# AdaLN block on one core: the second layer norm's rows are turned by DMA instead of TensorE

## The diff under test

The transposes of `turn_h` leave TensorE. ScalarE writes the normalized rows, now scaled by 2048, and their half-precision image; GpSimd writes the half-precision rest; two DMA transposes turn the two planes; VectorE adds them (`join_rows`), and ScalarE modulates from that sum rather than from PSUM. `turn_attn` and `residual` stand one unit sooner, the statistics one unit sooner and before that unit's rank part, `normalize` two tiles at a time after units 2 and 3 of the first half, and GpSimd's work on the rows before the whole of `kept_lo(b - 1, 1)`. The diff leaves out the declarations of buffers and semaphores.

```diff
@@ -58,6 +58,8 @@
 PLACES = 13
 HALF_AT = {i: 3 * i * P for i in range(TT)}
 PROB_SCALE = 2.0 ** 15
+
+ROW_SCALE = 2.0 ** 11
 
 
 def wait_alone(eng, semaphore, value):
@@ -912,7 +922,7 @@
         def turn_no(b):
 
 
-            return b * 2 * KT if isinstance(b, int) and b < 2 else 2 * 2 * KT + (b - 2) * 3 * KT
+            return b * KT if b < 2 else 2 * KT + (b - 2) * 2 * KT
 
         out_T_free = shared["out_T_free"]
         block = ctx.enter_context(nc.Block())
@@ -932,14 +942,25 @@
                 sp.wait_ge(y_ready, KT * (b + 1))
                 sp.dma_start(out[bass.ds(b, 1)].rearrange("o (t p) d -> p (o t) d", p=P), y_out[:, :, :]).then_inc(stored, 16)
 
+            def turn_rows(b):
+                for s, ready in enumerate((row_hi_ready, row_lo_ready)):
+                    sp.wait_ge(ready, TT * b)
+                    if b > 1:
+                        sp.wait_ge(rows_joined, KT * (b - 1))
+                    sp.dma_start_transpose(row_turned[s][:, :, :], row_half[s][:, :]).then_inc(rows_turned[s], 16)
+
             load(1, after=False)
             for n in range(2):
                 sp.dma_start(stage[n], wd_in[:, n * 1024:(n + 1) * 1024]).then_inc(staged[n], 16)
             load(2)
+            turn_rows(1)
             sp.wait_ge(out_T_free, 16 * (B + 1))
-            for b in range(3, B):
-                load(b)
-                store(b - 3)
+            for b in range(1, B - 1):
+                if b + 2 < B:
+                    load(b + 2)
+                if b >= 2:
+                    store(b - 2)
+                turn_rows(b + 1)
             for b in range(B - 3, B):
                 store(b)
             sp.wait_ge(stored, 16 * B)
@@ -955,26 +976,33 @@
 
             def layernorm_scale(b):
                 wait_alone(pool, stats_ready, b)
-                pool.tensor_scalar(var_eps[:, :], mv[:, :, 1], LN_EPS, 1.0, ALU.add, ALU.mult).then_inc(norm_steps, 1)
+                pool.tensor_scalar(var_eps[:, :], mv[:, :, 1], LN_EPS, ROW_SCALE ** -2, ALU.add, ALU.mult).then_inc(norm_steps, 1)
                 pool.tensor_scalar(neg_mean[:, :], mv[:, :, 0], -1.0, 1.0, ALU.mult, ALU.mult).then_inc(norm_steps, 1)
                 pool.wait_ge(norm_steps, 4 * b - 2)
                 pool.tensor_tensor(rstd[:, :], var_eps[:, :], minus_half[:, :], ALU.pow).then_inc(norm_steps, 1)
                 pool.wait_ge(norm_steps, 4 * b - 1)
                 pool.tensor_tensor(shift[:, :], neg_mean[:, :], rstd[:, :], ALU.mult).then_inc(norm_steps, 1)
 
-            def kept_lo(b, c, units=range(GROUP)):
-                for j in units:
+            def rows_lo(b):
+                if b > 1:
+                    pool.wait_ge(rows_turned[1], 16 * (b - 1))
+                for t in range(TT):
+                    pool.wait_ge(row_hi_ready, TT * (b - 1) + t + 1)
+                    pool.tensor_tensor(row_half[1][:, t * D:(t + 1) * D], x1_hat[:, t, :], row_half[0][:, t * D:(t + 1) * D],
+                                       ALU.subtract).then_inc(row_lo_ready, 1)
+
+            def kept_lo(b, c):
+                for j in range(GROUP):
                     pool.wait_ge(kept_hi, unit_no(b, c, j) + 1)
                     pool.tensor_tensor(kept[c][1][:, j, :], hid[c][:, j, :], kept[c][0][:, j, :].bitcast(F32),
                                        ALU.subtract).then_inc(kept_ready, 1)
 
             def batch(b, first=False, last=False):
-                if not first:
-                    kept_lo(b - 1, 1, range(2))
                 if not last:
                     layernorm_scale(b + 1)
+                    rows_lo(b + 1)
                 if not first:
-                    kept_lo(b - 1, 1, range(2, GROUP))
+                    kept_lo(b - 1, 1)
                 kept_lo(b, 0)
 
             for n in range(2):
@@ -994,19 +1022,25 @@
                     act.wait_ge(staged[n], 16)
                     act.copy(part(n, 0), stage[n]).then_inc(stage_hi, 1)
 
-            def normalize(b):
-
-                act.wait_ge(norm_steps, 4 * b)
-                for t in range(TT):
-                    act.activation(x1_hat[:, t, :], x1[:, bass.ds(b - 1, 1), t, :].rearrange("p o d -> p (o d)"), ACT.Identity,
+            def normalize(b, tiles):
+                if tiles[0] == 0:
+                    act.wait_ge(norm_steps, 4 * b)
+                    if b > 1:
+                        act.wait_ge(row_lo_ready, TT * (b - 1))
+                        act.wait_ge(rows_turned[0], 16 * (b - 1))
+                for t in tiles:
+                    act.activation(x1_hat[:, t, :], x1[:, b - 1, t, :], ACT.Identity,
                                    bias=shift[:, t:t + 1], scale=rstd[:, t:t + 1]).then_inc(x1_normed, 1)
-
-            def modulate(b, turn):
+                for t in tiles:
+                    act.wait_ge(x1_normed, TT * (b - 1) + t + 1)
+                    act.copy(row_half[0][:, t * D:(t + 1) * D], x1_hat[:, t, :]).then_inc(row_hi_ready, 1)
+
+            def modulate(b):
 
                 act.wait_ge(mod_picked, 2 * b)
                 for k in range(KT):
-                    act.wait_ge(turned, turn + k + 1)
-                    act.activation(h2_full[:, k, :], turn_ps[k][:, :], ACT.Identity, bias=mod_ln[:, 2 + k:3 + k],
+                    act.wait_ge(rows_joined, KT * (b - 1) + k + 1)
+                    act.activation(h2_full[:, k, :], h2_full[:, k, :], ACT.Identity, bias=mod_ln[:, 2 + k:3 + k],
                                    scale=mod_ln[:, k:k + 1]).then_inc(h2_full_ready, 1)
 
             def h_hi(b):
@@ -1048,20 +1082,17 @@
                     unit(b, 0, j)
                     if first and j == 1:
                         weight_hi(range(2))
+                    if j >= 2 and not last:
+                        normalize(b + 1, range(2 * j - 4, 2 * j - 2))
                 if not first:
                     kept_his(b - 1, 1)
                 if first:
                     act.wait_ge(down_weights_ready, 2)
                 unit(b, 1, 0)
-                silu_of(b, 1, 1)
+                unit(b, 1, 1)
+                unit(b, 1, 2)
                 if not last:
-                    normalize(b + 1)
-                magnitude(b, 1, 1)
-                if first:
-                    modulate(b + 1, turn_no(b + 1) - KT)
-                unit(b, 1, 2)
-                if not last and not first:
-                    modulate(b + 1, turn_no(b + 1) - KT)
+                    modulate(b + 1)
                 if not last:
                     act.wait_ge(unit_done, unit_no(b, 1, 3) + 1)
                     h_hi(b + 1)
@@ -1110,7 +1141,7 @@
             def pick_mods(b, after=True):
                 if after:
                     dve.wait_ge(h2_full_ready, KT * (b - 1))
-                dve.tensor_copy(mod_ln[:, 0:2], mods[:, 2 * CB:2 * CB + 2, bass.ds(b, 1)].rearrange("p m o -> p (m o)"))\
+                dve.tensor_scalar(mod_ln[:, 0:2], mods[:, 2 * CB:2 * CB + 2, b], 1.0 / ROW_SCALE, None, ALU.mult)\
                    .then_inc(mod_picked, 1)
                 dve.tensor_copy(mod_ln[:, 2:4], mods[:, 2 * SB:2 * SB + 2, bass.ds(b, 1)].rearrange("p m o -> p (m o)"))\
                    .then_inc(mod_picked, 1)
@@ -1120,6 +1151,14 @@
                     dve.wait_ge(h2_hi, KT * (b - 1) + k + 1)
                     dve.tensor_tensor(h2T[1][:, k, :], h2_full[:, k, :], h2T[0][:, k, :].bitcast(F32),
                                       ALU.subtract).then_inc(h2_ready, 1)
+
+            def join_rows(b):
+
+                for s in range(2):
+                    dve.wait_ge(rows_turned[s], 16 * b)
+                for k in range(KT):
+                    dve.tensor_tensor(h2_full[:, k, :].rearrange("p (t n) -> p t n", n=P), row_turned[0][:, k:TT * KT:KT, :],
+                                      row_turned[1][:, k:TT * KT:KT, :], ALU.add).then_inc(rows_joined, 1)
 
             def hidden(b, c, j, reused=True):
 
@@ -1176,25 +1215,23 @@
                 turn = turn_no(b)
                 for j in range(GROUP):
                     hidden(b, 0, j, reused=not first)
-                    if j == 1 and not last:
-                        pick_mods(b + 1, after=not first)
-                    if j == 3 and not first and not last:
+                    if j == 2 and not last:
                         statistics(b + 1)
                     if not first:
                         rank_part(b - 1, 1, j)
                     if j == 0 and y:
                         final(b - 2, turn, stores)
-                    if j == 2 and not last:
+                    if j == 1 and not last:
                         residual(b + 1, turn + (KT if y else 0))
-                if first:
-                    statistics(b + 1)
+                    if j == 3 and not last:
+                        pick_mods(b + 1, after=not first)
                 for j in range(GROUP):
-                    if j == GROUP - 1 and not last and not first:
+                    if j == GROUP - 1 and not last:
                         h_lo(b + 1)
```

(26 more changed lines are left out.)

## The program it belongs to

```python
sa, ca, ga, sb, cb, gb = mod                       # from silu(c) @ wmod, per batch
ga, gb = sign(ga) * max(|ga|, 0.25), sign(gb) * max(|gb|, 0.25)
h = layernorm(x) * (1 + ca) + sa
x = x + ga * attention(h)                          # 16 heads, causal, alibi, softmax
h = layernorm(x) * (1 + cb) + sb                   # x (8, 512, 256)
g = silu(h @ w_gate) * (h @ w_up)                  # (8, 512, 1024)
# of every 4 neighbours in the last axis, the 2 largest in magnitude are kept
x = x + gb * (sparsify_2to4(g) @ w_down)
```

## The kernel as it stood

| | before |
|---|---|
| median of 3 runs | 1595.51 us |
| profiled execution, its own time | 1596.08 us |
| its span in the trace | 1594.2 us |
| PE busy over the span | 1533.7 us (96%) |
| 1390 to 1425 us: PE busy of 35.00 | 34.98 us |
| same: DVE, ACT, POOL busy | 28.16, 19.20, 16.07 us |
| same: granted TensorE clock | 1.00 |
| 56 turns of `xin` by L1238, median of one | 273 ns |
| statistics L1104 (4) and L1107 (4), 1407.70 us | 1.40 and 0.38 us |
| count of wins, L1143 to L1147, from 1403.14 us | to 1405.75 us |
| `keep`, L1153 (4), from 1409.49 us | 2.47 us |
| down-cast of probs to half precision, L448 on ACT, mean | 459 ns |
| `half_lo` L388 on POOL, mean | 1006 ns |
| `turned_hi`, `turned_lo` (DMA transposes), issue to landing | 3.9 and 4.3 us |

### One profiled run, no edit

The page is one execution under the profiler, slowest core; times in us unless marked ns, Lnnn a source line. Parts: engine busy times, 40 slices in busy tenths (PEclk is TensorE's granted clock), DMA queues, the critical chain, the costliest instruction groups (busy, mean ns, idle before and its releaser), DMA issues. The chain is left out here.

```text
span 1594.2 us, 25650 instructions
## 1 busy us (share of the span) xinstructions
PE 1533.7 (96%) x8368; PEld 1338.9 (84%) x8368; DVE 1314.4 (82%) x2808; ACT 1133.3 (71%) x2515; POOL 970.7 (61%) x1220
## 2 busy tenths in 40 slices
PE   5799999999999999999999999999999889999997
PEld 4688888888888888888888888888888667888885
DVE  5788888888888888888888888888888748788876
ACT  4677777778777877877777778777777645555552
POOL 2467766776676667667766666677666734454454
PEclk9899999999999999999999999999999979999998
DMA  6454555545554645565455655455654620111100
GB/s 224 107 92 92 87 117 95 95 86 113 95 97 83 120 86 90 92 124 89 87 113 95 95 91 113 86 87 88 135 94 91 139 93 27 40 40 54 40 14 26
DMA packets 455461, 144.81 MB, mean 91 GB/s; under 512 B 435360, under 2 KB 447648, under 8 KB 455328
## 3 DMA queue, kind: packets, MB, share of 16 engines
q1 hardware_dynamic: 455328, 143.18, 46.3%
HBM read 25.70 MB, written 8.39 MB: 21 GB/s over the span
## 5 line engine op out<-in xcount | busy, mean ns | idle before, releaser
L382 POOL TENSOR_SCALAR probs<-probs,row_inv 128x512 f32<-128x512 f32 (+3 forms) x512 | 265.6, 540 | 407.3 <-DVE row_inv L636 389.0
L388 POOL TENSOR_TENSOR half_lo<-probs,half_hi 128x512 f16<-128x512 f32 (+3 forms) x512 | 499.2, 1006 | 17.8 <-DMA turned_lo<-half_lo 12.9
L480 ACT ACTIVATE probs<-probs,neg_max 128x512 f32<-128x512 f32 (+3 forms) x512 | 285.4, 558 | 267.2 <-DVE neg_max L631 266.5
L631 DVE CUSTOM_DVE_ANT_0 probs<-probs,key_rel 128x512 f32<-128x512 f32 (+3 forms) x512 | 268.6, 543 | 56.3 <-DVE probs L625 1.5
L625 DVE TENSOR_SCALAR probs<-ring 128x512 f32<-128x512 f32 (+1 forms) x384 | 227.5, 593 | 3.8 <-POOL half_lo L388 2.1
L448 ACT CAST half_hi<-probs 128x512 f16<-128x512 f32 (+3 forms) x512 | 208.2, 459 | 5.1 <-POOL probs L382 3.1
L454 ACT ACTIVATE pT_hi<-turned_hi 128x1664 fp32r<-128x1664 f16 x128 | 204.2, 1595 | 2.1 <-DMA turned_hi<-half_hi 2.1
L968 POOL TENSOR_TENSOR kept_lo<-hid,kept_hi 128x512 fp32r<-128x512 f32 x64 | 106.8, 1696 | 149.9 <-ACT kept_hi L1032 149.9
L612 DVE TENSOR_SCALAR pT_lo<-turned_lo 128x1664 fp32r<-128x1664 f16 x128 | 178.8, 1397 | 4.5 <-DMA turned_lo<-half_lo 4.3
L705 PE MATMUL ring<-kT_hi,qT_hi 128*128 128x512 f32 (+3 forms) x512 | 167.3, 327 | 14.0 <-DVE kT_lo L598 13.8
L774 PE MATMUL ring<-pT_lo,v_hi 128*128 128x512 f32 (+3 forms) x512 | 166.5, 325 | 0.0
(11 more groups left out here) (174 smaller groups left out, 4082.4 us busy)
## 6 DMA issues: line engine op xcount, KB each, us to landing
xin<-x SPq DMA_DIRECT2D x9, 512.0 KB, 4.8
out<-y_out SPq DMA_DIRECT2D x8, 512.0 KB, 2.9
attn_T<-out_T SPq DMA_DIRECT2D x7, 512.0 KB, 4.0
x<-x SPq DMA_DIRECT2D x7, 512.0 KB, 4.1
attn_in<-attn_T SPq DMA_DIRECT2D x7, 512.0 KB, 5.1
turned_hi<-half_hi SPq DMA_TRANSPOSE x128, 3.9
turned_lo<-half_lo SPq DMA_TRANSPOSE x128, 4.3
stage_pT<-wqT SPq DMA_DIRECT2D x2, 512.0 KB, 4.7
```

Of the source, the lines that this page charges most:

```text
L382: pool.tensor_scalar(blk, blk, row_inv[:, n:n + 1], PROB_SCALE, ALU.mult, ALU.mult).then_inc(probs_ready, 1)
L388: pool.tensor_tensor(half[1][:, cols], probs[:, AREA[i]:AREA[i] + WIDTH[i]], half[0][:, cols], ALU.subtract).then_inc(half_lo_ready, 1)
L480: act.activation(blk, blk, ACT.Exp, bias=neg_max[:, i:i + 1], scale=-1.0, accum_out=row_sum[:, n:n + 1]).then_inc(exp_done, 1)
L631: dve.tensor_tensor_reduce(blk, blk, key_rel[:, S - WIDTH[i]:S], -SLOPE[h], 3e38, ALU.add, ALU.min, neg_max[:, i:i + 1]).then_inc(max_read ...
```

## On the chip

The edit cost 1.8% of the run time.

The changed kernel takes 1624.28 us (median of 4 runs, 1618.93 to 1629.29) against 1595.4 us before: ratio 1.0185, 95% interval 1.0166 to 1.0204, 1.85% slower. The profiled execution took 1629.29 us, with a span of 1627.5 us; it is the slowest of the four, so differences read from the trace are some 4 us larger than the difference of the medians.

What follows compares the result with a forecast made beforehand. The prediction took TensorE (PE) as the MLP phase's bound: -1.0 + 1.6 + 2.9 = +3.5 us a batch, 17.5 us over five batches, plus 2 for batch 1, the first about even, gave 1615 us, range 1600 to 1630.

Steps and rivals of the forecast that it cites:

- Removing the transposes: TensorE's queue before the last unit's matmuls: eight transposes of turn_h leave, saving 0.8 to 1.0 us a batch.
- The turn of the attention's output: turn_attn, right behind unit 1's down matmuls, waits for VectorE's final: some 1.6 us a batch in five batches.
- The early normalize and GpSimd's rows: ScalarE's normalize between units 2 and 3, then GpSimd's rows_lo, delay kept_lo: TensorE waits some 2.9 us.
- The other engines follow TensorE: Mid MLP phase: TensorE, busy 34.98 of 35.00 us, is the bound; its queue's gains and waits count in full.
- My sum: Per batch: -1.0 + 1.6 + 2.9 = +3.5 us, for five batches 17.5 us; batch 1 adds 2.
- The DMA transposes would land in time: The two DMA transposes of the rows, about 4 us each, land before join_rows asks for them.
- The first batch about even: In the first batch, where TensorE had also waited 2.1 us for the rows, gains and losses about cancel.

## Review

### Why the prediction was right in its direction and short in its size

The forecast was 1615 us, 19.5 us slower than before; measured were 1624.28 us, 28.9 us slower. The main cause of the loss is the work that the DMA way puts on VectorE and ScalarE, inside a loop of dependences over all the engines that now sets the length of a batch: with the transposes back on TensorE, and the new order of everything else kept, the kernel took 1603.5 us, 21 us less. The new order alone costs the other 8 us: with it a batch lasts 37.3 us for 35.5 before, and 1.5 us of that is TensorE's wait for the add of the result, ahead of the turn of the attention's output.

- **Removing the transposes would save about 1 us a batch.** They did leave TensorE, but the saving is not seen: TensorE was no longer what the batch waits for, and stood waiting for 40.2 us in the MLP phase, against 12.2 us before.
- **The turn of the attention's output (`turn_attn`), a unit sooner, would wait 1.6 us for the add of the result.** It waited 1.92 us in each of the five batches that have both turns. With the add put ahead of the rank part, the 9.6 us of waiting went and the kernel took 1616.7 us, 7.5 us less. The mechanism was right; the saving was smaller than the wait, because TensorE then ran into a 0.76 us wait for `hid` behind the early normalize.
- **The early normalize and GpSimd's rows would delay kept_lo by 2.9 us.** The delay is there, mis-sized: TensorE waited 1.75 us a batch, 11.8 us in all. But the step from this wait to the time failed. With kept_hi and kept_lo put ahead of the rows 1.4 us of that wait were left and the kernel still took 1621.1 us; the wait for the rows of the next batch grew from 7.7 to 22.0 us in all. TensorE's waits all together did grow by about the loss, from 12.2 to 40.2 us; what fails is to price one of them by itself, as if its removal left the others as they are.
- **"The other engines follow TensorE."** True before the change, and the step that failed. I never laid VectorE's queue in the second half of a batch out: from 1471.66 to 1487.10 us, the end of `keep`, it shows no idle time, and the adds of the two turned planes stand in it. Without those adds the kernel took 1617.4 us, 6.9 us less, and a batch without a clock drop 39.03 us for 40.2, the 1.2 us of the adds. My sum had nothing for them, and nothing for ScalarE's casts, 0.6 us twice a batch.
- **The DMA transposes would land in time.** They did: the second ended at 1473.80 us, and VectorE came to add at 1478.29 us. They took 3.1 to 3.3 us from issue to landing. I find no cost of the DMA's latency here; what surrounds it costs.
- **The first batch about even.** It wasn't: TensorE waited up to 3.7 us for `hid` and 3.5 us for `hT_lo` there; the first matmul of batch 1 came at 1320.15 us, 2.5 us later than the 1317.67 of before.
- **TensorE's clock, left out of the sum.** In the batches that last 41.8 us the granted clock fell to half. Busy times of the changed kernel by stretch (length, PE, PEld, DVE, ACT, POOL, then granted clock, DMA share, GB/s):

```profile
1451.00:1452.00 1.00, 0.00 (x0) 0.00 (x0) 1.00 (x2) 0.00 (x0) 1.00 (x1) 1.00 0.00 0
1452.00:1453.00 1.00, 0.85 (x5) 0.85 (x6) 1.00 (x3) 0.27 (x1) 0.02 (x1) 0.74 0.00 0
1453.00:1454.00 1.00, 1.00 (x6) 0.99 (x5) 1.00 (x2) 0.36 (x1) 0.00 (x0) 0.50 0.00 0
1454.00:1455.00 1.00, 1.00 (x4) 0.72 (x3) 1.00 (x3) 0.00 (x0) 0.00 (x0) 0.50 0.00 0
```

TensorE had waited 1.93 us for the add of the result; its clock then went from 2.4 to 1.2 GHz, eight transposes took 1.70 us for 1.09, and the batch was 1.6 us longer than one without it (41.83 and 40.23 us). Three of the five batches had it, near 5 us in the profiled execution. With the transposes back on TensorE the granted clock stayed at 1.00 from 1360 to 1560 us. The Trainium skill's page "TensorE: Matmul & The Clock Gate" (Part 1: The HAM clock gate) says that an idle array is put on half its pulses and that activity gives the full clock back; the trace agrees in the two levels and in the order of wait and fall. The clock also goes with the spread of the changed kernel's runs: the one of 1618.93 us had a mean granted clock of 0.989, that of 1629.29 us 0.982.

Of the 21 us, the adds alone have a run of their own, some 7 us. Where the rest lies is read from two traces and not shown by a run for each part. Against the kernel with the transposes back on TensorE, a batch without a clock fall is 2.96 us longer (40.23 for 37.27 us): 1.26 us stand behind the casts (0.62 before unit 3's `hid`, 0.64 before the next), 0.43 us in the comparisons that run beside GpSimd, 1.20 us are the adds. Five such batches make 14.8 us and the three clock falls 4.8 us, of the 25.3 us between the two traces (1627.5 and 1602.2 us); the rest lies in the first and the last batches. GpSimd's subtraction for the rows is no large part: without it the kernel took 1624.8 us, and a batch was 0.5 us shorter.

### What to carry to other kernels

Taking work from the engine that is busy all the time (34.98 of 35.00 us here) pays only while the others have slack along the whole loop from one batch to the next; count what the replacement costs each of them, in the stretch where it stands, before the removed microseconds are booked. A DMA transpose of float32 rows isn't one DMA: here it was four casts, four subtractions, two transposes and two adds for 0.8 us of TensorE. And a wait in the profile is a place where the bound shows, not a price: ask which engine has no idle time, and what removing one wait hands to the next.

### What the runs showed of the hardware that I had not expected

The same comparison takes a different time by what GpSimd does beside it. Over 1024 and over 512 columns it took 1.21 and 0.68 us with GpSimd idle (the pair at 1494.43), and 1.71 and 1.77 us beside kept_lo (the pair at 1474.96). GpSimd loses too: of the four kept_lo from 1487.32 us, three took 1.28 to 1.30 us, and the last, beside a comparison of 2.78 us, took 2.78; of the four from 1470.30 us the last two, beside comparisons, took 2.80 and 2.27. The Trainium skill's page "SBUF — State Buffer" (SBUF: two separate sides) says that VectorE and GpSimd share one pair of ports, held by one of them for a whole instruction while the other is blocked, where the VectorE instruction has two inputs in SBUF and the GpSimd one reads SBUF; these have. The trace agrees so far as it shows the losses on both engines. With GpSimd's subtraction for the rows left out the loss moved from the pair (2.31 for 3.41 us) to another comparison (2.77 for 2.16), and the kernel's time stayed.

A wait of 1.9 us could end with or without a fall of the clock: in two of five batches the same wait at the same place left it at full (1493.97 us, the eight transposes in 1.09 us). What decides between the two is not shown here.
